# A five-layer graph network on one core: the first layer's scaling operations placed in three parts, and its segment scan placed earlier

## The edit

In the first layer ScalarE's step `enter` becomes four: `keep_targets` (the DMA that stores the target rows), and the sixteen scaling operations in three parts of 8, 4 and 4, the first behind `xt`, the second behind `hb`, the third behind `n_s(4)`. The step `rstd0` stays where it was. VectorE's `scan` goes ahead of `enter_stats` instead of behind it. The other layers keep their lists.

```diff
-            def enter(b):
+            def keep_targets(b):
                 act.wait_ge(x1_in[b.w], b.in4(S2))
                 act.dma_start(xd_d[...], X1[:, b.w, ET:, :]...).then_inc(xd_out[b.w], 16)
-                act.wait_ge(s0["nb"], b.now)
-                act.wait_ge(s["dst_turned"], b.oldest)
-                for g in range(S2):
-                    last = nc.scalar.activation(ST[:, b.w, g, :], X1[:, b.w, g, :], ACT.Relu, ...)
-                last.then_inc(s0["ready"], 1)
+
+            def enter(lo, hi):
+                def step(b):
+                    if lo == 0:
+                        act.wait_ge(s0["nb"], b.now)
+                        act.wait_ge(s["dst_turned"], b.oldest)
+                    for g in range(lo, hi):
+                        last = nc.scalar.activation(ST[:, b.w, g, :], X1[:, b.w, g, :], ACT.Relu, ...)
+                    if hi == S2:
+                        last.then_inc(s0["ready"], 1)
+                return step
 # ScalarE, first layer
-  (1, n_s(0)), (0, n_coef_set), (0, apply_src), (0, apply_dst), (2, n_t), (3, rstd0),
-  (1, n_s(1)), (2, xt), (2, n_sq(0)), (1, n_s(2)), (3, enter), (1, rstd(S2)), (2, xdt), (2, n_sq(1)),
-  (1, n_s(3)), (2, hb), (2, n_sq(2)), (1, n_s(4)), (2, n_sq(3))
+  (1, n_s(0)), (0, n_coef_set), (0, apply_src), (0, apply_dst), (2, n_t), (3, rstd0),
+  (1, n_s(1)), (2, xt), (3, keep_targets), (3, enter(0, 8)), (2, n_sq(0)), (1, n_s(2)), (1, rstd(S2)), (2, xdt), (2, n_sq(1)),
+  (1, n_s(3)), (2, hb), (3, enter(8, 12)), (2, n_sq(2)), (1, n_s(4)), (3, enter(12, S2)), (2, n_sq(3))
 # VectorE, first layer
-  (1, n_v(0)), (1, msg), (1, n_cf), (3, enter_stats), (1, scan), (1, n_v(1)), (1, join), (1, add_sums), ...
+  (1, n_v(0)), (1, msg), (1, n_cf), (1, scan), (3, enter_stats), (1, n_v(1)), (1, join), (1, add_sums), ...
```

More of the change, by code:

```diff
@@ L1694, in rstd0 @@
                 norm_rstd(nc, act, t0, s0, b, S2, epsc)
-            def enter(b):
+            def keep_targets(b):
                 act.wait_ge(x1_in[b.w], b.in4(S2))
                 act.dma_start(xd_d[bass.ds(b.i * P, P), :], X1[:, b.w, ET:, :].rearrange("p g f -> p (g f)")).then_inc(xd_out[b.w], 16)
-                act.wait_ge(s0["nb"], b.now)
-                act.wait_ge(s["dst_turned"], b.oldest)
-                for g in range(S2):
-                    last = nc.scalar.activation(ST[:, b.w, g, :], X1[:, b.w, g, :], ACT.Relu, bias=t0["nb"][:, g:g + 1], scale=t0["rs"][:, g:g + 1])
-                last.then_inc(s0["ready"], 1)
+            def enter(lo, hi):
[4 more added lines that the diff above has]
+                    for g in range(lo, hi):
+                        last = nc.scalar.activation(ST[:, b.w, g, :], X1[:, b.w, g, :], ACT.Relu, bias=t0["nb"][:, g:g + 1], scale=t0["rs"][:, g:g + 1])
+                    if hi == S2:
+                        last.then_inc(s0["ready"], 1)
+                return step
             def rstd(G):
@@ L1768, in begin, with order @@
                 act.wait_ge(weights, l + 1)
-            def order(first, nodes):
+            def order(nodes):
                 if not nodes:
                     return [(0, apply_last), (2, xt_last), (2, xdt), (1, rstd(ET)), (2, hb)]
[L1773 to L1777, removed]
+                return [(1, n_s(0)), (0, n_coef_set), (0, apply_src), (0, apply_dst), (2, n_t), (1, n_s(1)), (2, xt), (2, n_sq(0)), (1, n_s(2)),
+                        (1, rstd(S2)), (2, xdt), (2, n_sq(1)), (1, n_s(3)), (2, hb), (2, n_sq(2)), (1, n_s(4)), (2, n_sq(3))]
+            entering = [(1, n_s(0)), (0, n_coef_set), (0, apply_src), (0, apply_dst), (2, n_t), (3, rstd0), (1, n_s(1)), (2, xt), (3, keep_targets), (3, enter(0, 8)), (2, n_sq(0)), (1, n_s(2)),
+                        (1, rstd(S2)), (2, xdt), (2, n_sq(1)), (1, n_s(3)), (2, hb), (3, enter(8, 12)), (2, n_sq(2)), (1, n_s(4)), (3, enter(12, S2)), (2, n_sq(3))]
+            all_layers(act, begin, entering, order(True), order(False))
         @block.vector
@@ L1943, in order @@
                          (1, n_v(4)), (2, n_red(2)), (3, n_centre), (2, n_red(3))])
-            all_layers(dve, begin, order([(3, enter_stats)], [(3, enter_shifts)]), order([], []),
+            entering = [(1, n_v(0)), (1, msg), (1, n_cf), (1, scan), (3, enter_stats), (1, n_v(1)), (1, join), (1, add_sums), (3, enter_shifts),
+                        (0, n_out), (1, stats_src), (1, stats_dst), (1, n_v(2)), (1, norm(S2)), (2, n_red(0)),
+                         (1, norm_shifts(lambda b: (s["src_done"], b.prev), S2)), (1, n_v(3)), (3, n_stats), (2, n_red(1)), (3, n_moments),
+                         (1, n_v(4)), (2, n_red(2)), (3, n_centre), (2, n_red(3))]
+            all_layers(dve, begin, entering, order([], []),
                        [(1, msg), (0, gain_last), (1, scan), (0, sum_last), (1, join), (1, add_sums), (1, stats_dst), (1, norm(ET)),
```

## The program it belongs to

```python
h = jnp.maximum(_layernorm(x, axis=-1), 0.0)          # x is x1 here: "entering"
x1 = x + L1_gnn(h, ...)                               # five layers:
for l in range(5):
    h = _leaky(x @ W1[l] + b1[l]) @ W2[l] + b2[l]
    e = _leaky(edge_attr @ We1[l] + be1[l]) @ We2[l] + be2[l]
    msg = h[src] * e * dot_scale[l]
    agg = jax.ops.segment_sum(msg, dst, num_segments=n)
    out = x + agg * res_w[l]
    x = layernorm(out) * ln_g[l] + ln_b[l]
```

## Baseline

| What | Value |
|---|---|
| Median of three runs | 4062.15 us |
| The profiled execution's own time | 4059.16 us |
| Its span in the profile | 4057.6 us |
| Busy in the span | PE 63%, DVE 63%, POOL 51%, ACT 51% |
| Line 1702 (`enter`), 400 operations, first and last start | 1381.1 and 2028.7 us |
| Stretch 1500 to 1700 us, busy | POOL 136.75, ACT 137.59, DVE 131.69, PE 131.42 us |
| Granted TensorE clock, 1500 to 1700 us | 0.69 |
| Granted TensorE clock, 2300 to 2500 us (a later layer) | 0.94 |

### One profiled run, no edit

One profiled execution on the slowest core, in us unless ns is written; L12 is line 12 of the kernel. 1 busy time (PEld: TensorE's weight loads), 2 busy tenths in 40 slices (PEclk: granted clock), 3 DMA queues, 4 the chain that ended last, 5 costly groups with the idle time before them and its releaser, 6 DMA issues.

```text
span 4057.6 us, 56700 instructions
## 1 busy us (share of the span) xinstructions
PE 2545.5 (63%) x11786; PEld 1284.3 (32%) x11786; DVE 2538.2 (63%) x10962; ACT 2055.8 (51%) x5418; POOL 2063.2 (51%) x2017
## 2 busy tenths in 40 slices
PE   3777777717777266666657777577757777433332
PEld 2343443402222123332323433334424444211111
DVE  3444454429999366666658888588858888422322
ACT  0322222216656267676647777577757777322221
POOL 1577777610000576666235453554425444377776
PEclk9988888859999567666679898799879889665665
DMA  7444444434555233233223332333332333212210
GB/s 294 118 91 88 86 97 82 103 88 172 175 172 175 87 89 104 88 95 102 84 85 112 111 111 79 91 112 112 110 91 79 111 111 99 87 52 64 65 55 24
DMA packets 267872, 421.30 MB, mean 104 GB/s; under 512 B 109621, under 2 KB 120217, under 8 KB 265410
## 3 DMA queue, kind: packets, MB, share of 16 engines
q1 hardware_dynamic: 173862, 349.69, 26.5%
q0 software_dynamic: 80000, 36.56, 6.6%
q10 hardware_dynamic: 13808, 33.23, 2.1%
HBM read 242.38 MB, written 202.86 MB: 110 GB/s over the span
## 4 chain that ended last, share of the span: by engine, by line
PE 19%; DVE 17%; ACT 14%; issue 10%; DMA 3%; POOL 3%; DVEq 0%; ACTq 0%; POOLq 0%; SPq 0%
PE bank L1581 4%; PE banks L1625 4%; PE bank L1583 3%; ACT ly_ST L1702 3%; DVE ly_t_st L1849 3%; DVE ly_ON L1923 3%; ACT ly_SQ L1742 3%; ACT ly_HB L1690 2%; ACT ly_NS L1721 2%; ACT ly_NS L1713 2%; DVE ly_t_st L1844 2%; DVE ly_WT L1895 2%; POOL ly_ST L1518 2%; DMA ly_ST<-st_d,ly_gi 2%; PE banks L1634 1%
## 5 line engine op out<-in xcount | busy, mean ns | idle before, releaser
L1518 POOL DMA_INDIRECT ly_ST<-st_d,ly_gi x800 | 860.5, 1076 | 666.8 <-DMA ly_ST<-st_d 349.5
L1625 PE MATMUL banks<-rhs,ly_TT 64*125 64x320 f32 x1600 | 408.4, 589 | 365.6 <-ACT ly_SQ L1742 345.2
L1505 POOL DMA_INDIRECT ly_X<-x_d,ly_gi x400 | 414.2, 1036 | 131.8 <-issue 122.2
L829 POOL DMA_INDIRECT agg_d<-fs_sums,fs_addi x200 | 330.4, 1652 | 192.2 <-DMA agg_d<-fs_sums,fs_addi 73.4
L1895 DVE TENSOR_REDUCE ly_WT<-ly_SQ 125x10 f32<-125x640 f32 x400 | 325.0, 813 | 84.6 <-ACT ly_SQ L1742 83.1
L1742 ACT ACTIVATE ly_SQ<-banks 125x640 f32<-125x640 f32 x400 | 279.1, 698 | 106.3 <-PE banks L1625 98.1
L1625 PEld LDWEIGHTS banks<-rhs,ly_TT 64*125 64x125 f32 x1600 | 153.7, 222 | 565.8 <-issue 563.4
L1555 PE MATMUL bank<-ident,ly_ST 128*128 128x128 f32 x500 | 91.8, 314 | 350.8 <-DMA ly_ST<-st_d,ly_gi 326.7
L1849 DVE BATCH_NORM_STATS2 ly_t_st<-bank 128x6 f32<-128x64 f32 x1000 | 142.0, 212 | 247.6 <-PE bank L1604 247.6
L1498 POOL COPY ly_gi<-srci 128x8 int32 (+1 forms) x25 | 5.1, 205 | 549.5 <-DVE ly_SS L1785 488.0
L835 POOL DMA_INDIRECT fs_G<-in_x_dram,fs_gi x200 | 219.2, 1096 | 61.6 <-issue 50.9
(11 more groups left out here) (346 smaller groups left out, 6620.0 us busy)
## 6 DMA issues: line engine op xcount, KB each, us to landing
ly_ST<-st_d SPq DMA_DIRECT2D x100, 512.0 KB, 5.6
st_d<-ly_NS SPq DMA_DIRECT2D x77, 512.0 KB, 6.3
e_d<-fs_E SPq DMA_DIRECT2D x125, 256.0 KB, 2.1
ly_E<-e_d SPq DMA_DIRECT2D x125, 256.0 KB, 8.3
st_d<-ly_NS SPq DMA_DIRECT2D x25, 1024.0 KB, 7.8
out_dram<-ly_ON SPq DMA_DIRECT2D x102, 250.0 KB
x_d<-fm_Y SPq DMA_DIRECT2D x99, 256.0 KB, 2.0
agg_d<-flags ACTq DMA_DIRECT2D x16, 1566.5 KB, 30.5
```

Source lines behind the costliest of these rows:

```text
L829: pool.indirect_dma_start(out=agg_d, out_offset=bass.IndirectOffsetOnAxis(ap=addi[:, b.u, k:k + 1], axis=0), in_=sums[:, b.u, k, :], in_of ...
L1505: pool.indirect_dma_start(out=X1[:, b.w, k, :], out_offset=None, in_=x1_d, in_offset=bass.IndirectOffsetOnAxis(ap=gi[:, b.w, k:k + 1], axi ...
L1518: pool.indirect_dma_start(out=ST[:, b.w, k, :], out_offset=None, in_=st_rows, in_offset=bass.IndirectOffsetOnAxis(ap=gi[:, b.w, k:k + 1], ...
L1625: last = nc.tensor.matmul(NODE[a][0:CP, 0:LEAD], TT[a * F:(a + 1) * F, b.w, q * CP:(q + 1) * CP], rhs[a * F:(a + 1) * F, :], start=True, s ...
```

## On the chip

Run time went down by 2.7%.

The kernel with the change takes 3948.76 us (median of four runs, 3942.17 to 3960.98) against 4061.70 us before (median of four runs), 113 us less: a ratio of 0.9726, with a 95% interval of 0.9687 to 0.9764. The profiled execution took 3942.17 us, its span is 3940.6 us.

A forecast was written before the change was run, and what follows sets the result against it. The prediction took engines waiting in turn to bound the first layer's body; 5.1 less 1.1 gives 4.0 us a body, 92 us over some 23 bodies, so 4062 becomes 3970 us, with 8 chances in 10 for 3930 to 4015.

The forecast's parts named there:

- No engine is full; the engines wait for each other in turn: First layer: a body takes 27.34 us because engines wait for each other in turn, none of them being full.
- The block's removal is worth 5.1 us for a body: ScalarE, first layer: moving the sixteen scalings from ahead of a squaring frees the matmul pair's 5.09 us idle per body.
- The first eight scalings are nearly free: Between source activation and first squaring: 2.7 us of scalings go where ScalarE idled 2.62 us, nearly free.
- The four ahead of the third squaring give back 1.1 us: Ahead of the third squaring: 1.35 us of scalings meet 0.28 us of idle, so about 1.1 us return to the path.
- The last four cost nothing: Ahead of the fourth squaring: the matmuls that follow do not wait for that squaring, so nothing is counted.
- VectorE's order counts for nothing: VectorE, first layer: work only reordered, entering variance 1.3 us later, following sums no earlier; nothing counted.
- A period of 23.3 us instead of 27.3, over 23 bodies, 92 us: First layer: 5.1 less 1.1 saves 4.0 us a body, over some 23 of 25 bodies, 92 us.
- GpSimd's gathers cap the gain: GpSimd, first layer: gathers need 21.7 us a body, just below the new period, capping a larger gain at about 5.6 us.
- The way to the other side: First layer: squarings delayed by each part's whole length and GpSimd starting late; period grows about 1 us, kernel 4085 us.
- a higher clock: TensorE, first layer: a clock above this stage's 0.69 would help as far as the gathers' cap; no size counted.

## Afterwards

### Why the prediction was right, and where a size was off

The forecast was 3970 us, in a range of 3930 to 4015; measured were 3948.76 us. The main cause of the outcome is the place of ScalarE's block of sixteen scalings in the first layer. ScalarE works its list in order, and the block stood between the second activation and the squarings that the node matmuls wait for, on the chain that sets the time of a body. Moved away from there, into and around an idle stretch of ScalarE, it lets a body of the first layer take 22.0 us instead of 26.8. With ScalarE's list changed and VectorE's order left as before, the kernel took 3940.87 us, a ratio of 0.9722; with VectorE's order changed alone it took 4051.17 us, a ratio of 0.9985; with the sixteen scalings uncut behind the source activation 3952.70 us, a ratio of 0.9749.

The offsets below are counted from the node output of a body (`ly_ON`), in one body before and one after; the message matmuls (line 1581) follow the fourth matmul pair.

- *No engine is full; the engines wait for each other in turn.* Right. Busy times hardly moved (ScalarE 2055.8 and 2047.0 us), and the time fell by 113 us.
- *The block's removal is worth 5.1 us for a body.* Right in kind, too small: the third matmul pair starts 5.45 us earlier. I had taken the idle time of that pair on TensorE, 5.09 us, which began only when TensorE had finished its other work. ScalarE's own rows come nearer: the block of 5.41 us and the 0.45 us of idle before it, less the 0.30 us that ScalarE now waits for a variance there, give 5.56 us.
- *The first eight scalings are nearly free.* Right: the first squaring started 3.24 us behind the node output before and 3.11 us after. The pair that it reads took 1.43 and 0.81 us there; in a body of the kernel before whose first pair took 0.81 us, the squaring started after 2.61 us. Where that pair is quick, the part holds the squaring back by 0.5 us.
- *The four ahead of the third squaring give back 1.1 us.* Right: 0.95 us by the offsets before and after. With these four moved behind the fourth squaring, the third squaring starts 1.31 us earlier than with the change, and the kernel took 3929.97 us, 11 us less than with the three parts and VectorE's old order.
- *The last four cost nothing.* Right: the message matmuls start 4.52 us earlier, the third squaring 4.50 us.
- *VectorE's order counts for nothing.* Right, a ratio of 0.9985 alone, with an interval that holds 1.
- *A period of 23.3 us instead of 27.3, over 23 bodies, 92 us.* The saving was sized at 4.0 us and came to 4.72 us in the two bodies read, and to 4.8 us in the mean; 24 intervals show it, not 23. This is what the forecast lacked: 0.35 us from the block's size, 0.15 us from the four scalings ahead of the third squaring, 0.2 us behind the message matmuls, and one more body.
- *GpSimd's gathers cap the gain.* Right as a bound, and near: 21.5 us for a body against a period of 22.0 us. The changed kernel does not reach it, since nobody waits for a gather after the start; with the four scalings moved behind the fourth squaring it does (VectorE waits 15 times for one).
- *The way to the other side: each part delays a squaring by its whole length, and GpSimd starts late.* Neither happened. Of the parts only the second took back a notable piece of the gain, and GpSimd, which had waited 61.5 us for the scalings before, does not wait for them any more.

The granted clock of TensorE rose from 0.69 to 0.76 between 1500 and 1900 us. The forecast named a higher clock as a help and did not count it, and it carries only a small part of the gain. In the bodies read, the message matmuls took 2.08 us before and 2.07 us after, the four matmuls of line 1583 behind them 1.98 us in both, and the saving there is 4.72 us. In every second body after the change those four took 1.15 to 1.39 us, and the body 21.5 to 21.6 us instead of 22.6 to 23.0. An estimate from these bodies is half a us for a body in the mean. No run holds the clock fixed, so this share is an estimate and not shown by itself.

The length of the block can be read from the Trainium skill too. Its page "ScalarE: Activation LUTs", section "What ACT_TABLE_LOAD costs", gives an operation whose scale and bias are constants 186 ns and 0.833 ns for each element, 93 ns more for each operand that is a column of 128 values, and an overlap of 93 ns between neighbours. An estimate by that page for 64 elements with two such operands is 425 ns, and about 332 ns from start to start; this case's trace agrees, with a median of 425 ns and 5.41 us for sixteen. By that estimate most of the block is a cost per operation, which neither the parts nor the place change.

### What to carry to other kernels

On an engine that works its list in order, a block of work for a later body costs time by what stands behind it. Look for the idle stretches of that engine within one period and who ended them, and put the block there. Try it uncut first, even where it does not fit whole: in this kernel the uncut block of 5.40 us, put where ScalarE had 2.62 us of idle, took 3952.70 us, and three parts with VectorE's old order 3940.87 us, against 4058.46 us before. Size such a move by the offsets of the steps within one period, on the engine that holds the block, and not by another engine's wait; read more than one body, since neighbouring bodies differed here by 1 us; and look which engine comes next, here GpSimd with 21.5 us a body.

### What the hardware showed that I had not expected

The same list of work ran at two paces by turns. With the change, bodies of 22.6 to 23.0 us, in which the four matmuls of line 1583 took 1.98 us, alternated with bodies of 21.5 to 21.6 us, in which they took 1.15 to 1.39 us. TensorE's clock moves between two levels, 1.2 and 2.4 GHz, and the same four matmuls of a pair take 1.43 or 0.81 us in neighbouring steps of one body.

Other places of ScalarE's work came with other shares of the two paces, and a delay was in part paid back. With the block uncut behind the source activation, the message matmuls of line 1581 started 0.86 us later in the body read, but took 1.12 us instead of 2.07; in the stretch from 1500 to 1900 us the mean of that line was 1138 ns with the change and 855 ns there, and the granted clock 0.76 and 0.79. The idle time just ahead does not settle which pace comes. With the change TensorE stood idle for 2.44 us ahead of the fourth pair, and line 1581 took 2.07 us; with the uncut block it stood idle for 0.89 us there both in a body with 1.12 us and in one with 2.07 us. What decides stays open.
